# Inverse row sums of a linear-attention block, widened by pairs of heads in place of halves of the partitions

## The edit

`z_wide` is still filled in two transfers. Before, the first wrote partitions 0 to 63 of all eight pairs and the second partitions 64 to 127, and both counted on one semaphore; every `normalise(g)` waited for both. After, the first writes all 128 partitions of pairs 0 to 3 and the second those of pairs 4 to 7, each with a semaphore of its own; `normalise(0)` and `normalise(1)` wait for the first alone, `normalise(2)` and `normalise(3)` for the second. The first transfer now waits for the previous sequence's `normalise(1)` and the second for `normalise(3)`; before, both waited for `normalise(3)`. A transfer keeps its 512 KB; a partition's contiguous row in it has 4 x 256 x 4 = 4,096 bytes in place of 8 x 256 x 4 = 8,192.

```diff
--- before.py
+++ after.py
@@ -293,8 +293,8 @@
         pv_done = [sem(f"pv_done{g}") for g in range(PAIRS // 2)]
         y_copied = [sem(f"y_copied{g}") for g in range(PAIRS // 2)]
         keys_added, rowsum_copied = sem("keys_added"), sem("rowsum_copied")
-        sums_loaded, denom_done, z_done, z_out, z_widened = (
-            sem(n) for n in ("sums_loaded", "denom_done", "z_done", "z_out", "z_widened"))
+        sums_loaded, denom_done, z_done, z_out = (sem(n) for n in ("sums_loaded", "denom_done", "z_done", "z_out"))
+        z_widened = [sem(f"z_widened{h}") for h in range(2)]
         y_normed = [sem(f"y_normed{g}") for g in range(PAIRS // 2)]
         x1_done = sem("x1_done")
         bn2_done, mv2_done, var2_done, rstd2_done, xn2_done = (
@@ -352,6 +352,15 @@
 
             def run(it):
                 b, nxt = it.b, 1 - it.parity
+
+                def widen(h):
+                    reach_apart(sp, z_out, times(16, b, 0), w_loaded["q"])
+                    reach_apart(sp, y_normed[2 * h + 1], b - 1, w_loaded["q"])
+                    pairs = slice(h * PAIRS // 2, (h + 1) * PAIRS // 2)
+                    sp.dma_start(z_wide[:, pairs, :].rearrange("p g n -> p (g n)"),
+                                 z_dram[:, pairs].rearrange("i g n -> i (g n)").unsqueeze(1)
+                                 .broadcast_to([2, DV, PAIRS // 2 * L])).then_inc(z_widened[h], 16)
+
 
                 if HEAD in it.parts:
                     store_parts(b, 0, "q")
@@ -370,16 +379,14 @@
                     stack(b, 0, "q", nxt)
                 if SUM in it.parts:
                     reach_apart(sp, z_done, b + 0, w_loaded["q"])
-                    reach_apart(sp, z_widened, times(32, b, -1), w_loaded["q"])
+                    for h in range(2):
+                        reach_apart(sp, z_widened[h], times(16, b, -1), w_loaded["q"])
                     sp.dma_start(z_dram.rearrange("i g (c n) -> (i g c) n", n=T * H), z[:, :]).then_inc(z_out, 16)
                 if HEAD in it.parts:
                     stack(b, 1, "k", nxt)
                 if SUM in it.parts:
-                    reach_apart(sp, z_out, times(16, b, 0), w_loaded["q"])
-                    reach_apart(sp, y_normed[PAIRS // 2 - 1], b - 1, w_loaded["q"])
-                    for i in range(2):
-                        sp.dma_start(z_wide[i * DV:(i + 1) * DV, :, :],
-                                     z_dram[i].unsqueeze(0).broadcast_to([DV, PAIRS, L])).then_inc(z_widened, 16)
+                    widen(0)
+                    widen(1)
                 if EXP in it.parts:
                     reach_apart(sp, y_out_done, b - 2, w_loaded["q"])
                     sp.dma_start(out_v[batch(b) - 3], y_out[:, :, :]).then_inc(stored, 16)
@@ -671,7 +678,7 @@
 
                 def normalise(g):
 
-                    reach(dve, z_widened, times(32, b, -1))
+                    reach(dve, z_widened[g // 2], times(16, b, -1))
                     reach(dve, y_copied[g], b - 1)
                     part = y_sb[par][:, 2 * g:2 * g + 2, :]
                     dve.tensor_tensor(part, z_wide[:, 2 * g:2 * g + 2, :], part, ALU.mult).then_inc(y_normed[g], 1)
```

## The program it belongs to

```python
x = L0_attn_hidden_states                              # (32, 256, 128)
# attention, on the normalised x: 16 heads, 16 features, 64 values
A = tril(einsum('bhnf,bhmf->bhnm', taylor(q), taylor(k)))
y = einsum('bhnm,bhme->bhne', A, v)
z = 1.0 / (einsum('bhlf,bhlf->bhl', taylor(q), cumsum(taylor(k), axis=2)) + EPS)
y = y * z[..., None]
x = x + y.transpose(0, 2, 1, 3).reshape(b, l, 16 * 64) @ Wo
# experts, on the normalised x: the two best by the first token
h = gelu(einsum('bsd,bkde->bkse', x_norm, W1[idx]) + b1[idx])
x = x + sum_k(einsum('bkse,bkef->bksf', h, W2[idx]) + b2[idx]) / 2
```

## Where the time went without the edit

| | before |
|---|---|
| time, median of 3 runs (lowest to highest) | 691.9 us (690.53 to 692.34) |
| time of the profiled execution | 691.15 us |
| its span | 689.1 us |
| mean granted TensorE clock | 0.985 of full speed |
| TensorE (PE) busy | 653.2 us, 95% |
| VectorE (DVE) busy | 553.6 us, 80% |
| ScalarE (ACT) busy | 466.3 us, 68% |
| GpSimd (POOL) busy | 374.3 us, 54% |
| chain that ended last: TensorE's share | 90% |
| the same: share of transfers (DMA) | 2% |
| transfers into `z_wide` | 64 of 512 KB, median 6.2 us from issue to landing |
| DMA packets in all | 89,388 |

### Profiler output for the unedited kernel

The page is one execution under the profiler, slowest core; times in us unless marked ns, Lnnn a source line. Parts: engine busy times, 40 slices in busy tenths (PEclk is TensorE's granted clock), DMA queues, the critical chain, the costliest instruction groups (busy, mean ns, idle before and its releaser), DMA issues.

```text
span 689.1 us, 18121 instructions
## 1 busy us (share of the span) xinstructions
PE 653.2 (95%) x5958; PEld 435.2 (63%) x5958; DVE 553.6 (80%) x1279; ACT 466.3 (68%) x739; POOL 374.3 (54%) x651
## 2 busy tenths in 40 slices
PE   3889999999999999999999999999999999999954
PEld 1446676667666666666666666666666766766653
DVE  7578888888888888888888888888888888887721
ACT  1787867777666777767678676766867776677400
POOL 1354756565655656555555555565556565556621
PEclk9999999999999999999999999999999999999976
DMA  3497645455654545566455556645556565544330
GB/s 106 142 244 199 177 137 137 137 161 163 175 160 141 138 129 166 158 169 171 134 138 136 160 157 166 174 140 137 135 153 161 162 177 146 142 129 120 79 78 15
DMA packets 89388, 100.77 MB, mean 146 GB/s; under 512 B 16146, under 2 KB 76818, under 8 KB 85266
## 3 DMA queue, kind: packets, MB, share of 16 engines
q1 hardware_dynamic: 89362, 100.44, 53.5%
HBM read 78.39 MB, written 21.50 MB: 145 GB/s over the span
## 4 chain that ended last, share of the span: by engine, by line
PE 90%; DVE 3%; DMA 2%; POOL 1%; issue 1%; POOLq 1%; ACT 1%; SPq 0%; ACTq 0%; DVEq 0%
PE ps_y L827 25%; PE ps_m L883 18%; PE ps_m L873 13%; PE ps_m L840 8%; PE ps_m L863 7%; PE ps_s L807 6%; PE ps_m L904 4%; PE ps_m L913 4%; PE ps_s L810 2%; PE ps_m L891 2%; PE ps_m L850 2%; DMA k_stack<-qk_parts 1%; PE ps_m L897 1%; DMA qk_parts<-qk_parts_sb 1%; POOLq L434 1%
## 5 line engine op out<-in xcount | busy, mean ns | idle before, releaser
L426 POOL TENSOR_SCALAR_AFFINE_SELECT a_sb<-a_sb 128x512 f32<-128x512 f32 x256 | 201.8, 795 | 173.8 <-DVE a_sb L640 173.8
L482 ACT ACTIVATE a_sb<-ps_s,t_scale 128x768 f32<-128x768 f32 x256 | 216.4, 899 | 98.2 <-PE ps_s L810 97.1
L640 DVE TENSOR_SCALAR a_sb<-a_sb 128x768 f32<-128x768 f32 x256 | 176.5, 701 | 31.5 <-ACT a_sb L482 31.3
L827 PE MATMUL ps_y<-a_sb,v_sb 128*64 128x256 f32 (+1 forms) x2048 | 194.7, 332 | 0.5 <-ACT y_sb L490 0.5
L827 PEld LDWEIGHTS ps_y<-a_sb,v_sb 128*64 128x64 f32 x2048 | 127.1, 136 | 57.6 <-issue 20.8
L883 PE MATMUL ps_m<-wo_sb,y_sb 128*128 128x128 f32 x1024 | 124.9, 281 | 0.0
L883 PEld LDWEIGHTS ps_m<-wo_sb,y_sb 128*128 128x128 f32 x1024 | 119.1, 195 | 5.5 <-issue 5.3
L646 DVE TENSOR_TENSOR a_sb<-a_sb 128x512 f32<-128x512 f32 x128 | 101.6, 794 | 0.4 <-POOL a_sb L426 0.4
L504 ACT ACTIVATE v_sb<-ps_m,v_scale 128x512 f32<-128x512 f32 x128 | 85.6, 688 | 12.9 <-PE ps_m L873 8.4
L677 DVE TENSOR_TENSOR y_sb<-z_wide,y_sb 128x512 f32<-128x512 f32 x128 | 80.3, 688 | 1.9 <-DMA z_wide<-inverse_sums 1.9
L490 ACT ACTIVATE y_sb<-ps_y 128x512 f32<-128x512 f32 x128 | 76.4, 597 | 4.8 <-PE ps_y L827 4.7
(11 more groups left out here) (75 smaller groups left out, 787.5 us busy)
## 6 DMA issues: line engine op xcount, KB each, us to landing
z_wide<-inverse_sums SPq DMA_DIRECT2D x64, 512.0 KB, 6.2
qk_parts<-qk_parts_sb SPq DMA_DIRECT2D x64, 256.0 KB, 2.2
q_stack<-qk_parts SPq DMA_DIRECT2D x64, 256.0 KB, 3.1
k_stack<-qk_parts SPq DMA_DIRECT2D x64, 256.0 KB, 3.3
x_in<-in_L_attn_hidden_states SPq DMA_DIRECT2D x32, 128.0 KB, 2.2
x_res<-in_L_attn_hidden_states SPq DMA_DIRECT2D x32, 128.0 KB, 2.2
out<-y_out SPq DMA_DIRECT2D x32, 128.0 KB, 1.8
w_sb<-in_L_ffn_W SPq DMA_DIRECT2D x2, 512.0 KB
```

The source lines that it names most:

```text
L426: pool.affine_select(out=blocks, in_=blocks, compare_op=ALU.is_ge, fill=0.0, base=0, pattern=[[0, 2], [0, 2], [1, P]], channel_multiplier= ...
L482: nc.scalar.activation(a_sb[par][:, p, :, P:P + HC], ps_s[p % 2][:, :, 0:HC], ACT.Square, bias=1.0, scale=t_scale[:, 0:1]).then_inc(square ...
L640: dve.tensor_scalar(part, part, 1.0, None, ALU.add).then_inc(one_added[p], 1)
L827: last = pe.matmul(ps_y[i * DV:(i + 1) * DV, p % 2, 0:cols[1] - cols[0]], v_sb[side][:, t, h * DV:(h + 1) * DV], a_sb[side][:, p, i, cols[ ...
```

## A guess before measuring

The prediction took TensorE to bound the kernel (busy 95%, 90% of the chain). Its terms, 0 to -1.9 us once and 0 us in each other iteration, gave no change: 691.4 us, range 689.6 to 693.1 us.

## On the chip

Change in run time: +45.2%.

| | before | after |
|---|---|---|
| time, median | 691.44 us | 1004.48 us |
| time of the profiled execution | 691.15 us | 1004.6 us |
| its span | 689.1 us | 1002.5 us |
| TensorE busy | 95% | 73% |
| VectorE busy | 80% | 53% |

After against before the ratio is 1.4522, with a 95% interval of 1.4489 to 1.4554: 313 us slower. (The medians are those of the runs in which the two were timed against each other.)

The account below looks back on a forecast made before the run.

Parts of the forecast that it names:

- the bytes and the number of transfers stay: Transfers into `z_wide`: no work removed, longest landing 7.7 us; landings may grow to about 10 us without effect.
- halved rows could double the landing: Transfers into `z_wide`: landing 12.4 us instead of 6.2, third multiplication 0.5 us late in about 30 iterations, 15 us: 707 us.
- each sequence has some 3 us of room: Mid-run, second transfer lands by about 390.9 us; VectorE's first multiplication starts at 393.88, some 3 us later.
- an earlier first half gains nothing: VectorE waits for these transfers once, 1.9 us; gain on the end about 0, at most 1.9 us, otherwise 0 us.

## Afterwards

### Why the prediction was wrong

**The main cause.** The new transfers name the two heads of a pair as the slowest dimension of their source, and with that two DMA engines carry each of them in place of sixteen. In the trace after the change the transfers into `z_wide` keep 0.12 of the sixteen engines busy (50 GB/s, 406 to 412 us) where they kept 0.86 busy (217 GB/s, 384 to 388 us in the kernel before), there are 896 = 64 x 14 fewer small packets, and the inverse sums of a sequence are complete 22.9 us after the first issue. VectorE's waits for these landings grew from 1.9 to 333.0 us in all. In the kernel before VectorE comes to its first multiplication by them 11.8 us after the issue. With the pairs kept, each transfer split in two and the source written with 64 as its slowest dimension the kernel took 691.66 us, ratio 1.0011 (0.9993 to 1.0028); with the same four transfers per sequence and the 64 repeats written as 2 x 32 it took 1035.95 us. That one pair of runs shows the cause: the two programs differ in nothing else.

The Trainium skill states the rule on its page DMA: Bandwidth & Descriptors, section Why a DMA increments its semaphore by 16 and not by 1: a transfer that SyncE issues gets the largest number of engines up to 16 that divides the slowest dimension (sizes of 1 aside) of both access patterns, and only these engines post a completion. By it 128 and 2 give 2, 64 and 64 give 16, 64 and 2 give 2, 64 and 4 give 4; the traces agree in every case, by the counts of packets under 512 B, 16,146 before (16 engines, 64 transfers): 15,250 (2 engines, 64 transfers), 17,170 (16 engines, 128 transfers), 15,378 (2 engines and 128 transfers, and again 4 engines and 64 transfers).

**Step: the bytes and the number of transfers stay, so landings stay near those of the kernel before, at most 7.7 us for a transfer, and with the shorter rows not beyond some 10 us.** This is the step that failed. The bytes did stay (100.77 MB in both traces), but the number of engines that carry them fell from sixteen to two, and the last pairs of a sequence landed 22.9 us after the first issue. The prediction looked at the shape only as the length of a row, 4,096 bytes for 8,192, and never at the order of the source's dimensions, which stood in the diff as `broadcast_to([2, DV, ...])`.

**Step: halved rows could double the landing, a late third multiplication, 707 us.** This way to a slower end had the wrong mechanism and was too small. With rows of 4,096 bytes on 16 engines the kernel was level with the one before, and no transfer of 256 KB took more than 5.7 us to land.

**Step: each sequence has some 3 us of room, and what is late beyond it reaches TensorE in full, once per sequence.** No run had a landing that grew within the room, so its size was not tried. Beyond it this way of counting held: in the kernel before the third multiplication is due 13.0 us after the issue (395.1 - 382.09), after the change the pairs that it needs land at 22.9 us, and 9.9 us late in each of 31 sequences are 307 us. The stretch from the first to the last of these issues grew by 303 us, from 656.2 - 50.0 = 606.2 us to 958.1 - 49.2 = 908.9 us, of the 313 us in all. So the size of the landing was wrong, and not the price of being late. The trace also shows why the pipeline never catches up, which the prediction did not say: once the landing is the last to arrive, it closes a loop. The chain of waits after the change goes round it for each sequence (start us, us, what):

```profile
404.21 22.19 DMA z_wide<-inverse_sums
...
427.03 0.69 DVE y_sb L684
427.72 0.61 DVE qk_parts_sb L659
...
428.39 0.37 SPq L336
...
429.00 0.56 SPq L351
...
430.42 2.52 DMA inverse_sums<-z
...
433.00 0.55 SPq L360
```

VectorE takes its work in order, so the low part of k and the next inverse sums stand behind the multiplications that wait; SyncE issues in order, so the store of k's parts, the loads behind it and the store of the inverse sums come before the next widening. From the landing to the next issue that is 433.00 - 426.42 = 6.6 us, which added to the landing of 22.9 us gives 29.5 us for this sequence; over the run the issues come 908.9 / 31 = 29.3 us apart. In the kernel before, where TensorE's work is 90% of the chain, they come 606.2 / 31 = 19.6 us apart. With the kernel before and its repeats written as 2 x 32, the landing of 28.5 us and 7.6 us to the next issue gave 36.1 us in the sequence looked at, 35.2 us on average over the run, and 1193.4 us; as 4 x 16, 16.9 + 7.6 = 24.5 us in the sequence looked at, 26.0 us on average, and 897.23 us.

**Step: an earlier first half gains nothing.** This held. With the pairs split, two semaphores and 16 engines on each transfer VectorE's one wait fell from 1.9 to 0.2 us and the time did not change.

**The clock is a consequence.** In the kernel after TensorE's granted clock was 1.00, the level of 2.4 GHz, while it had work (404.8 to 414.8 us). When the normalised values came, after 6.8 us without a matmul, it was 0.50, the level of 1.2 GHz (427.1 to 429.0 us), and it was back at 1.00 from 431 us on; the mean matmul of the output product went from 281 to 377 ns. By the chain it has little part in the loss: TensorE is 3% of it.

### What to carry to other kernels

Read a transfer's access pattern from its slowest dimension before its bytes: a broadcast written as one transfer [2, 64, n] took two DMA engines, 10.17 us for 512 KB, where transfers written [64, n] took sixteen. In a trace this shows as transfers that are slow while the DMA share is low, and in the count of the smallest packets, since here every engine that took part posted one. A transfer off the critical path has room only up to the point where it becomes the last to land; past it, add what must run from the landing to its next issue, because here, with engines that work in order, that sum became the period.

### What the runs showed that was not expected

**Long rows.** Rows of 8,192 bytes were slower than rows of 4,096 where few engines read the same broadcast row. On two engines 1 MB landed 28.5 us after the first issue in the kernel before with its repeats written as 2 x 32, against 23.4 us in rows of 4,096 bytes with the same 2 x 32. The long rows were slow for part of the time only (two windows of that first kernel; the columns are its length in us, the busy time of PE, PEld, DVE, ACT and POOL, TensorE's clock, the DMA share and GB/s):

```profile
406.00:412.00 6.00, 6.00 (x50) 3.72 (x48) 4.86 (x9) 5.46 (x9) 3.34 (x5) 1.00 0.11 29
422.00:428.00 6.00, 0.00 (x0) 0.00 (x0) 0.00 (x0) 0.00 (x0) 0.00 (x0) 0.60 0.13 52
```

They moved 29 GB/s while the compute engines worked and 52 GB/s while these stood still; the rows of 4,096 bytes after the change moved 50 GB/s while the compute engines worked. Why is open: no run separates the row's length from the order in which the heads are read, or the compute engines' work from the place in the transfer.

**Transfers behind.** Few engines did not only slow their own transfer. Transfers issued behind it, whose patterns were not changed, landed late: 13.9 us after the issue for `x_res` and 14.2 us for `out`, against 2.2 and 1.8 us before. They follow the widening: 19.1 us for both in the kernel before with its repeats as 2 x 32, 10.1 and 10.2 us as 4 x 16. The issue of the small transfers of row sums took up to 5.7 us of SyncE's time for one after the change, against 0.7 us at most before. That these queue behind the widening's rows on the same engines is the likely reading, and was not tried by itself.
